# A decoder layer's cross stage and feed-forward in one block, with 16 weight chunks made ternary during the cross stage

## The chip, the cores and the metric

The kernel runs on one core of one Trainium2 chip. The metric is the device time of one execution in microseconds (us). The engines are named as in the profile: PE (TensorE, matmuls), PEld (its weight loads), DVE (VectorE), ACT (ScalarE), POOL (GpSimd) and SP, whose queue issues nearly all DMAs. Each engine runs its own instructions in order; engines wait for each other on semaphores.

## What is computed

One decoder layer on 16 x 64 tokens of width 512, in float32: an int4-quantised attention with rope, a cross attention with a linear (softmaxed-key, softmaxed-query) form, and a gated feed-forward with ternary weights, each followed by a residual and a layer norm. The two last parts are what the change touches:

```python
def cross(q, k, v, Wq, Wk, Wv, Wo, bo, g):
    qh, kh, vh = (project(a, W) for a, W in ((q, Wq), (k, Wk), (v, Wv)))     # 8 heads of 64
    qh = softmax(qh, axis=-2) * SCALE
    kh = softmax(kh, axis=-1)
    context = einsum('bhdn,bhen->bhde', kh, vh)
    out = einsum('bhde,bhdn->bhen', context, qh)
    out = einsum('bcn,oc->bon', out, Wo) + bo
    return out / max(norm(out, axis=1), 1e-12) * g * sqrt(64)

def bitlinear(x, w, scale):
    thr = mean(abs(w)) * 0.7
    return einsum('bsd,od->bso', x, sign(w) * (abs(w) > thr) * scale)

def ffn(x, ...):                                            # 512 -> 2048 -> 512
    return bitlinear(silu(bitlinear(x, gate_w, ..)) * bitlinear(x, up_w, ..), down_w, ..)
```

## The kernel before

Tokens are cut into 8 tiles of 128 rows. Four blocks follow each other, and every engine meets the others between two blocks: `prepare_block`, `attention_block`, `cross_block` and `ffn_block`.

`cross_block` (from L867). Every engine goes through the same list of slots, n = 0 to 76. The first 64 (`ALL`) are 8 slots for each of 8 tiles, s = n % 8 being the place in the tile: one slot projects and softmaxes a 128 x 512 piece of keys and of queries. The other work is laid into the slots with a lag. In a slot PE does `ql` (L1026), `kl` (L1003) for the next slot, `gm` (L1058), the transposes `trk` (L1068) and `trp` (L1075, for the piece three slots back), and in two of eight slots the 8 matmuls into `nb` at L1087. DVE does `k_neg` (L1148), `q_rcp` (L1152), `k_bias` (L1156), `q_max` (L1160), `p_q` (L1163), `q_sum` (L1172), and at s = 2 and 6 `m_sb` (L1184), which waits for L1087. DVE's `q_rcp` of slot n waits until POOL has scaled a piece (L1313, "norm" below) in slot n-1, and PE's `trp` waits for the same norm. POOL also subtracts for the splits at s = 1 and 5 (L1301, L1305).

The later stages of a tile are spread over the slots of the two tiles behind it (L877 to L879, first number of each pair); for the last tile, behind which nothing comes, a second number gives slots after 64:

```python
    LATE = 13
    ATTEND, SQUARE, NORM, SPREAD, REST, ADD, STATS, SCALE, LAST = ((3, 3), (7, 4), (8, 5), (11, 7), (12, 8), (13, 9),
                                                                   (14, 10), (15, 11), (16, 12))
    ROOT = (9, 6)
```

ATTEND is PE's L1014 (16 matmul records for a tile), SQUARE ACT's L1278 and L1279, NORM PE's L1100, ROOT POOL's power and copy (L1322, L1325), SPREAD PE's L1108, REST DVE's L1200, ADD POOL's L1332, STATS and SCALE DVE's L1205 to L1212 with POOL's L1337, LAST POOL's L1342, which writes the tile's rows `x2_rows`. Thus LAST of tile j stands at s = 0, and ROOT of tile j at s = 1, of later tiles. Both are there in tiles 3 to 7.

`ffn_scales` (L1124 to L1141, DVE, with a transpose and a matmul on PE at L1033 and L1036) works on the scale tables after slot 64.

The feed-forward weights come as 48 chunks of 128 x 512 float32 through a ring `raw` of 8 places. `compare` (L854, on POOL) makes `below`, `quantise` (L862, on DVE) makes the ternary bf16 chunk from `raw` and `below`. The cross block loads the first 8 chunks after tile 0 (L988), and makes the first 4 (`EARLY`) ternary on DVE, both operations, in its last slots. The other 44 are made in `ffn_block`, with `compare` on POOL.

`ffn_block` (L1346). PE first transposes 4 pieces of the rows of tiles 0 to 3 (L1403, a "turn"; ACT and DVE split the result in two float16 parts, L1502 and L1451), then does 32 units of 8 gate and 8 up matmuls (L1414), 16 units for each half of the tokens, then the down matmuls (L1427). Between units 3 and 12 stand the four turns of the second half. ACT does Silu (L1511) and `h_hi` (L1514), DVE `h` (L1459) and `h_lo` (L1463) of a unit. Each of the 8 output tiles is then normed (L1468 to L1479) and stored.

Of the kernel before, what the change touches and what calls it, by code (L numbers as in the profile page):

```python
# [23 lines left out]
P = 128  # L24
# [812 lines left out]
RAW = 8  # L837
EARLY = 4
# [28 lines left out]
def cross_block(nc, ins, keep, x1_dram):  # L867
# [3 lines left out]
    half_of = keep["half_of"]  # L871
    wq_scale, k_scale, c_inv = xf[:, 0:1], xf[:, 6:7], xf[:, 5:6]
# [4 lines left out]
    LATE = 13  # L877
    ATTEND, SQUARE, NORM, SPREAD, REST, ADD, STATS, SCALE, LAST = ((3, 3), (7, 4), (8, 5), (11, 7), (12, 8), (13, 9),
                                                                   (14, 10), (15, 11), (16, 12))  # L879
    ROOT = (9, 6)  # L880
    with ExitStack() as ctx:
# [4 lines left out]
        x_res = sb("x_res2", [P, D], F32)  # L886
        u = sb("u", [P, XH * XD], F32)
        wv = sb("wv", [XD, XH * XD], F32)
        wo = sb("wo", [XD, XH * XD], F32)
# [3 lines left out]
        e_k = sb("e_k", [P, 2, D], F32)  # L893
        p_q = sb("p_q", [P, NQ, D], F32)
# [28 lines left out]
        inverse = sb("inverse", [P, 1], F32)  # L923
        kl = ps("kl", [P, 2, D], F32)
# [5 lines left out]
        nb = ps("nb", [P, D], F32)  # L930

# [6 lines left out]
        m = {name: sem("x_" + name) for name in names}  # L938
        m["ct_in"] = [sem("x_ct_in0"), sem("x_ct_in1")]
# [11 lines left out]
        def schedule(eng, slot):  # L951
            for n in range(ALL + LATE):
                slot(n // SLOTS, n % SLOTS, n)

        @block.sync
        def _(sp):
# [29 lines left out]
            tile(0)  # L986
            for q in range(RAW):
                sp.dma_start(keep["raw"][:, q, :], ffn_chunk(ins, q)).then_inc(keep["raw_in"][q], 16)  # L988
            for i in range(1, TILES):
                tile(i)  # L990
            residual_rows(TILES - 1)
            sp.wait_ge(m["tables_in"], 48)
            for q in range(RAW):
                sp.wait_ge(keep["raw_in"][q], 16)

        @block.tensor
        def _(pe):
# [21 lines left out]
            def slot(i, s, n):  # L1019
# [14 lines left out]
                if isinstance(n, int) and n == ALL + 3:  # L1034
                    pe.wait_ge(m["s_done"], 4)
                    nc.tensor.matmul(kl[:, 0, 0:1], keep["ones"][0:1, :], smx[:], start=True, stop=True  # L1036
# [41 lines left out]
                if t == 2 and live(n, NT, ALL):  # L1078
                    if isinstance(n, int) and n == NT + 2:
                        pe.wait_ge(m["u_done"], 1)  # L1080
                    pe.wait_ge(m["g_copied"], seq)
# [29 lines left out]

            key_logits(0)
            schedule(pe, slot)

        @block.vector
        def _(dve):
            nc.vector.memset(half8[:], -0.5).then_inc(m["half8_set"], 1)
            gate_s, up_s, down_s = keep["gate_s"], keep["up_s"], keep["down_s"]

            def ffn_scales(step):  # L1120

                if step == 0:
# [6 lines left out]
                    nc.vector.tensor_scalar(speak[:], speak[:], TINY, None, ALU.max).then_inc(m["s_done"], 1)  # L1129
                if step == 2:  # L1130
                    dve.wait_ge(m["s_across"], 1)
                    nc.vector.tensor_reduce(smx[:], kl[0:1, 0, 0:P], AX.X, ALU.max).then_inc(m["s_done"], 1)
                if step == 4:
                    dve.wait_ge(m["s_across"], 2)
                    nc.vector.tensor_scalar(power[:].bitcast(I32), kl[:, 0, 0:1].bitcast(I32), EXP_BITS, None,
# [7 lines left out]
            def slot(i, s, n):  # L1143
# [45 lines left out]
                if isinstance(n, int) and n >= ALL:  # L1189
                    ffn_scales(n - ALL)  # L1190
# [22 lines left out]
                if 4 <= n - ALL < 4 + EARLY:  # L1213
                    compare(nc, dve, nc.vector, keep, n - ALL - 4)
# [428 lines left out]
```

## Time and profile before

| | |
|---|---|
| median of three runs | 1027.92 us (1026.1 to 1028.17) |
| profiled execution, its own time | 1029.62 us |
| its span, first to last instruction | 1027.7 us |
| busy: PE, DVE, ACT, POOL | 930.8, 772.6, 627.4, 508.9 us |
| mean granted clock of TensorE | 0.972 of full speed |

From the timeline: the cross stage starts with its first split at 584.5 us, slot 64 is reached at about 820 us, the last rows of the cross stage are ready at 849.1 us, and the feed-forward's first gate matmul is at 853.5 us. A tile of the middle of the cross stage takes 29.7 us.

### The profile page before, as it was taken

To read this page: it belongs to the slowest core of one execution; us is meant where nothing else is said; L and a number is where in the kernel's file an instruction comes from. 1 tells how busy PE (TensorE), PEld (TensorE's weight loads), DVE (VectorE), ACT (ScalarE), POOL (GpSimd) and SP (SyncE) were. 2 spreads that over 40 slices of the span, in tenths; PEclk is the share of its full clock that TensorE was granted. 3 is DMA by queue.
4 is the path that set the end of the run, shared out by engine and by line. 5 is a ranking of instruction groups with operands and counts; after the bars stand their busy time and mean duration, and the time that the engine had idled before them with its cause. 6 is when DMAs were issued, how large, how long until landed. Compare 5 with 4: busy or idle time off the path is not lost. (4 is left out here: it accounts for less than half of the span.)

```text
span 1027.7 us, 24340 instructions
## 1 busy us (share of the span) xinstructions
PE 930.8 (91%) x9038; PEld 613.0 (60%) x9038; DVE 772.6 (75%) x1495; ACT 627.4 (61%) x1598; POOL 508.9 (50%) x420
## 2 busy tenths in 40 slices
PE   0559999999999999999999599999999949999997
PEld 0557767767777777777776155555555534444443
DVE  6679989999668777867676288888888846866544
ACT  2367878878666666666666278888888714343200
POOL 1458878878622233222322144557765569964000
PEclk9889999999999999999999789999999978999999
DMA  8745555453212232213101131111100004431011
GB/s 323 242 146 168 159 196 156 162 156 84 66 43 83 86 119 86 91 31 119 43 12 33 42 108 42 33 42 38 41 32 28 16 10 127 140 93 52 1 41 41
DMA packets 46803, 90.74 MB, mean 88 GB/s; under 512 B 6048, under 2 KB 12064, under 8 KB 46688
## 3 DMA queue, kind: packets, MB, share of 16 engines
q1 hardware_dynamic: 45008, 87.76, 26.9%
q8 instruction: 73, 1.20, 0.5%
q10 hardware_dynamic: 1680, 1.44, 0.4%
q14 instruction: 42, 0.34, 0.1%
HBM read 84.82 MB, written 4.36 MB: 87 GB/s over the span
## 5 line engine op out<-in xcount | busy, mean ns | idle before, releaser
L462 PE MATMUL pj<-keep_xt_hi,keep_weights 128*128 128x128 f16 x2560 | 234.2, 222 | 27.5 <-PEq L68 11.8
L462 PEld LDWEIGHTS pj<-keep_xt_hi,keep_weights 128*128 128x128 f16 x2560 | 197.8, 99 | 48.2 <-issue 41.7
L462 PE MATMUL pj<-keep_xt_lo,keep_weights 128*128 128x128 f16 x1280 | 225.8, 222 | 0.0
L815 POOL TENSOR_TENSOR rot<-by_cos,by_sin 128x640 f32<-128x640 f32 x64 | 108.4, 1694 | 234.7 <-DVE by_sin L569 234.7
L532 PE MATMUL oacc<-keep_weights,c_hi 128*128 128x512 f16 x512 | 153.4, 381 | 2.5 <-DVE c_lo L678 2.5
L742 ACT ACTIVATE by_sin<-pj 64x256 f32<-64x256 f32 (+1 forms) x256 | 110.6, 432 | 40.2 <-PE pj L462 35.2
L462 PEld LDWEIGHTS pj<-keep_xt_lo,keep_weights 128*128 128x128 f16 x1280 | 127.1, 99 | 0.0
L767 ACT ACTIVATE probs<-probs,neg_max 128x64 f32<-128x64 f32 x256 | 85.9, 336 | 28.4 <-DVE neg_max L658 23.8
L1313 POOL TENSOR_TENSOR p_q<-p_q,q_rcp 128x512 f32<-128x512 f32 x64 | 66.8, 1043 | 67.1 <-DVE q_rcp L1152 63.2
L532 PE MATMUL oacc<-keep_weights,c_lo 128*128 128x512 f16 x256 | 97.5, 381 | 0.0
L854 POOL TENSOR_SCALAR keep_below<-keep_raw,keep_thr 128x512 bf16<-128x512 f32 x44 | 78.6, 1797 | 25.9 <-DVE keep_ternary L862 25.2
L532 PEld LDWEIGHTS oacc<-keep_weights,c_hi 128*128 128x128 f16 x512 | 46.0, 98 | 49.1 <-DVE c_lo L678 3.1
L678 DVE TENSOR_TENSOR c_lo<-pv,c_hi 128x512 f16<-128x512 f32 x64 | 43.7, 683 | 40.2 <-ACT c_hi L776 39.9
L567 DVE TENSOR_TENSOR by_cos<-pj,keep_cos 128x256 f32<-128x256 f32 (+1 forms) x128 | 61.8, 483 | 13.2 <-ACT by_sin L742 13.2
L569 DVE TENSOR_TENSOR by_sin<-by_sin,keep_sin 128x256 f32<-128x256 f32 (+1 forms) x128 | 69.3, 541 | 0.0
L1252 ACT ACTIVATE e_k<-kl,k_bias,keep_xfac 128x512 f32<-128x512 f32 x64 | 49.9, 780 | 30.6 <-DVE k_bias L1156 30.4
L688 DVE TENSOR_TENSOR qk_lo<-rot,qk_hi 128x640 f16<-128x640 f32 x64 | 63.7, 995 | 1.5 <-ACT qk_hi L784 1.4
L1514 ACT ACTIVATE h_hi<-h 128x512 f16<-128x512 f32 x32 | 20.2, 630 | 65.0 <-DVE h L1459 65.0
L776 ACT ACTIVATE c_hi<-pv 128x512 f16<-128x512 f32 x64 | 38.0, 594 | 34.4 <-PE pv L545 33.6
L805 POOL TENSOR_TENSOR keep_weights<-keep_ffn_in,keep_weights 128x512 f16<-128x512 f32 x30 | 42.8, 1427 | 19.9 <-ACT keep_weights L729 19.2
L471 PE MATMUL pj<-keep_weights,keep_xt_hi 128*128 128x128 f16 x512 | 51.5, 223 | 0.0
L824 POOL TENSOR_TENSOR probs<-probs,rcp 128x256 f32<-128x256 f32 x64 | 46.8, 732 | 9.4 <-DVE rcp L671 9.4
(216 smaller groups left out, 2412.1 us busy)
## 6 DMA issues: line engine op xcount, KB each, us to landing
keep_weights<-in_w_int SPq DMA_DIRECT2D x28, 640.0 KB, 5.5
keep_raw<-in_ffn_w SPq DMA_DIRECT2D x48, 256.0 KB, 2.7
keep_ffn_in<-scale_scratch SPq DMA_DIRECT2D x30, 256.0 KB, 3.5
keep_ffn_in<-in_ffn_w SPq DMA_DIRECT2D x24, 256.0 KB, 3.7
keep_wqk_lo<-scale_scratch SPq DMA_DIRECT2D x15, 256.0 KB, 4.2
keep_x_out<-scale_scratch SPq DMA_DIRECT2D x14, 256.0 KB, 3.2
keep_wqk_hi<-in_ffn_w SPq DMA_DIRECT2D x12, 256.0 KB, 3.6
keep_wqk_lo<-in_ffn_w SPq DMA_DIRECT2D x12, 256.0 KB, 4.2
```

Of the source, the lines that this page charges most:

```text
L462: last = nc.tensor.matmul(pj[:, out:out + HD], w[:, g, k, at:at + HD], xs[:, k * P:(k + 1) * P], start=(k == 0 and part == 0), stop=(k == ...
L471: last = nc.tensor.matmul(pj[:, V_AT:V_AT + HD], xs[:, k * P:(k + 1) * P], w[:, g, k, QK:PC], start=(k == 0 and part == 0), stop=(k == KT ...
L532: last = nc.tensor.matmul(o_ps(t), cs[:, m % 2, cols], w[:, g, h, PC:WC], start=(g == 0 and h == 0 and part == 0), stop=(g == GROUPS - 1 a ...
L567: nc.vector.tensor_tensor(by_head(by_cos[:, a:b]), by_head(pj[:, at:at + b - a]), cos[:, None, :].to_broadcast(shape), ALU.mult)
L569: last = nc.vector.tensor_tensor(by_head(by_sin[:, a:b]), by_head(by_sin[:, a:b]), sin[:, None, :].to_broadcast(shape), ALU.mult)
L688: nc.vector.tensor_tensor(qk_lo[:], rot[:], qk_hi[:], ALU.subtract).then_inc(qk_split, 1)
L742: nc.scalar.activation(by_sin[to:to + HALF, a:b], pj[of:of + HALF, at:at + b - a], ACT.Copy).then_inc(swapped, 1)
L767: last = nc.scalar.activation(probs[:, cols], probs[:, cols], ACT.Exp, bias=neg_max[:, h:h + 1], accum_out=psum_row[:, h:h + 1])
L815: nc.gpsimd.tensor_tensor(rot[:].rearrange("p (b h q) -> p h b q", b=2, h=GH + 1), by_cos[:].rearrange("p (h b q) -> p h b q", h=GH + 1, b=2),
L854: on.tensor_scalar(keep["below"][:, q % BELOW, :], keep["raw"][:, q % RAW, :], keep["thr"][:, 3 + matrix:4 + matrix], None, ALU.is_lt).the ...
L1252: nc.scalar.activation(e_k[:, s % 2, :], kl[:, n % 2, :], ACT.Exp, bias=k_bias[:], scale=k_scale, accum_out=z_k[:, b, t:t + 1]).then_inc(m ...
L1313: nc.gpsimd.tensor_tensor(p3, p3, q_rcp[:, :, None].to_broadcast([P, XH, XD]), ALU.mult).then_inc(m["q_normed"], 1)
```

## The change

`cross_block` and `ffn_block` become one block, `cross_ffn_block`. All engines go through the slots to n = 64. From there each slot of the tail stands behind a piece of the feed-forward: slots 65 to 68 behind the four first turns, slots 69 to 77 behind the units 0 to 8. The last tile's stages after SQUARE's and ATTEND's move one slot later. The turns of the second half stand behind the units 9, 11, 13 and 14. The feed-forward's tiles are laid over tiles of the cross stage that are no longer read (with a wait each, once), its PSUM tiles over the cross stage's.

`EARLY` becomes 16: at s = 0 and 4 of each of the 8 tiles POOL does one `compare`, at s = 1 and 5 DVE one `quantise`. The first 8 chunks are loaded ahead of tile 0's rows, two more behind each tile. The rest is made ternary one chunk in each of units 0 to 8, two in 9 to 15, one in each of 16 to 24. `ffn_scales` moves to slots 10 to 12, on `nb` instead of `kl`.

```diff
-EARLY = 4
+EARLY = 16
-    LATE = 13
-    ATTEND, SQUARE, NORM, SPREAD, REST, ADD, STATS, SCALE, LAST = ((3, 3), (7, 4), (8, 5), (11, 7), (12, 8), (13, 9),
-                                                                   (14, 10), (15, 11), (16, 12))
-    ROOT = (9, 6)
+    ATTEND, SQUARE, NORM, SPREAD, REST, ADD, STATS, SCALE, LAST = ((3, 4), (7, 5), (8, 6), (11, 8), (12, 9), (13, 10),
+                                                                   (14, 11), (15, 12), (16, 13))
+    ROOT = (9, 7)
+    LATE = 14
+    SLOTS_IN_TURNS = 1 + KT
+    turn_after = {9: 0, 11: 1, 13: 2, 14: 3}
+    def made_by(n):
+        return min(CHUNKS, EARLY + min(n, 9) + 2 * min(max(n - 9, 0), HT - 9) + max(n - HT, 0))
...
         def schedule(eng, slot):
-            for n in range(ALL + LATE):
+            for n in range(ALL + 1):
+                slot(n // SLOTS, n % SLOTS, n)
+        def late_slot(slot, n):
+            if n < ALL + LATE:
                 slot(n // SLOTS, n % SLOTS, n)
...
+            def raw_in(q):
+                reached(sp, keep["raw_used"], q - RAW + 1)
+                sp.dma_start(keep["raw"][:, q % RAW, :], ffn_chunk(ins, q)).then_inc(keep["raw_in"][q % RAW], 16)
...
                 if i > 0:
                     residual_rows(i - 1)
+                for q in range(RAW + 2 * i, RAW + 2 * i + 2):
+                    raw_in(q)
...
-                if isinstance(n, int) and n == ALL + 1:
+                if n == SLOTS + 3:
                     pe.wait_ge(m["s_done"], 3)
-                    nc.tensor.transpose(kl[0:1, 0, 0:P], speak[:], ident[:]).then_inc(m["s_across"], 1)
+                    pe.wait_ge(m["m_scaled"], 2)
+                    nc.tensor.transpose(nb[0:1, 0:P], speak[:], ident[:]).then_inc(m["s_across"], 1)
...
             key_logits(0)
             schedule(pe, slot)
+            for k in range(KT):
+                turn(0, k)
+                late_slot(slot, ALL + 1 + k)
+            for n in range(NB * HT):
...
+                reached(pe, f["silu_done"], n - 1)
+                project(w_gate, gp[n % 2], b, j, f["gate"], 2 * j)
+                reached(pe, f["h_done"], n - 1)
+                project(w_up, up_ps[n % 2], b, j, f["up"], 2 * j + 1)
+                late_slot(slot, ALL + SLOTS_IN_TURNS + n)
+                if b + 1 < NB and j in turn_after:
+                    turn(b + 1, turn_after[j])
...
-                if isinstance(n, int) and n >= ALL:
-                    ffn_scales(n - ALL)
+                if SLOTS + 2 <= n <= SLOTS + 4:
+                    ffn_scales(n - SLOTS - 2)
+                if s in (1, 5) and live(n, 0, ALL):
+                    quantise(nc, dve, keep, 2 * i + b)
...
-                if 4 <= n - ALL < 4 + EARLY:
-                    compare(nc, dve, nc.vector, keep, n - ALL - 4)
-                    quantise(nc, dve, keep, n - ALL - 4)
...
             schedule(dve, slot)
+            for k in range(KT):
+                split_low(k)
+                late_slot(slot, ALL + 1 + k)
+            for n in range(NB * HT):
+                for q in range(made_by(n), made_by(n + 1)):
+                    quantise(nc, dve, keep, q)
+                hidden(n)
+                late_slot(slot, ALL + SLOTS_IN_TURNS + n)
+                if n in turn_after:
+                    split_low(KT + turn_after[n])
...
                     nc.gpsimd.tensor_tensor(p3, p3, q_rcp[:, :, None].to_broadcast([P, XH, XD]),
                                             ALU.mult).then_inc(m["q_normed"], 1)
+                if s in (0, 4) and live(n, 0, ALL):
+                    compare(nc, pool, nc.gpsimd, keep, 2 * i + s // NT)
```

## Rows read from the trace of the kernel before

**Rows 1.** Chain that ended last, in time: start us, us, engine, tile, line

```profile
851.91 1.73 PE tx L1403 x8
853.64 1.41 PE gp L1414 x6
...
855.66 1.73 PE up_ps L1414 x8
...
867.74 0.44 PE tx L1403 x4
...
966.18 48.36 PE dn L1427 x224
```

**Rows 2.** Table by stretches: us; busy PE, PEld, DVE, ACT, POOL; clock; DMA share; GB/s

```profile
720.00:760.00 40.00, 38.60 (x282) 22.89 (x280) 34.53 (x79) 32.67 (x66) 25.53 (x23) 1.00 0.12 37
...
820.00:830.00 10.00, 6.78 (x57) 4.83 (x55) 4.63 (x19) 4.74 (x9) 6.87 (x6) 1.00 0.00 0
830.00:840.00 10.00, 4.68 (x28) 2.73 (x24) 5.80 (x11) 1.27 (x2) 4.23 (x3) 0.81 0.07 26
840.00:850.00 10.00, 2.67 (x11) 2.40 (x12) 3.40 (x11) 0.00 (x0) 7.57 (x7) 0.50 0.00 0
```

**Rows 3.** Timeline of the tail, 821 to 833 us: start, us, engine, line

```profile
821.77 0.60 ACT L1264 ACTIVATE e_t<-trk 128x512 f32<-128x512 f32 x1
822.03 0.63 PE L1075 MATMUL trp<-keep_ident,p_q 128*128 128x128 f32 x4 [1.18 <-POOL p_q L1313]
822.50 0.95 PE L1100 MATMUL nb<-keep_half_of,sq 128*128 128x2 f32 x8
...
825.06 1.66 POOL L1322 TENSOR_TENSOR rn<-ss,half 128x8 f32<-128x8 f32 x1
...
826.00 1.06 PE L1087 MATMUL nb<-u,g_t 128*128 128x128 f32 x8
...
828.62 3.65 PE L1014 MATMUL ob<-p_t,m_sb 128*64 128x512 f32 x16
...
832.21 1.16 PE L1108 MATMUL nb<-keep_ident,rn_wide 128*128 128x128 f32 x8
```

**Rows 4.** Timeline of POOL in slots 0 to 2 of a middle tile

```profile
733.07 2.08 POOL L1342 TENSOR_SCALAR keep_x_rows<-z,mv,rstd 128x512 f32<-128x512 f32 x1
735.31 1.05 POOL L1313 TENSOR_TENSOR p_q<-p_q,q_rcp 128x512 f32<-128x512 f32 x1 [0.16 <-ACT cs L1231]
...
741.20 1.04 POOL L1313 TENSOR_TENSOR p_q<-p_q,q_rcp 128x512 f32<-128x512 f32 x1
```

**Rows 5.** Timeline of PE in slot 3 of the same tile

```profile
742.90 0.60 PE L1075 MATMUL trp<-keep_ident,p_q 128*128 128x128 f32 x4
```

**Rows 6.** The compare's and the quantise's own lines: ns min/median/max

```profile
L854 POOL TENSOR_SCALAR keep_below<-keep_raw,keep_thr x44: 1557/1780/2070, 849.8 to 952.0; 128x512 bf16<-128x512 f32 x44
...
L862 DVE SCALAR_TENSOR_TENSOR keep_ternary<-keep_raw,keep_thr,keep_below x48: 737/745/1636, 834.6 to 964.9; 128x512 bf16<-128x512 f32 x48
```

**Rows 7.** Timeline of DVE: waits in tile 1 and in a middle tile (741)

```profile
631.07 0.69 DVE L1160 TENSOR_REDUCE q_max<-ql 128x8 f32<-128x512 f32 x1 [0.19 <-PE ql L1026]
...
634.65 0.69 DVE L1160 TENSOR_REDUCE q_max<-ql 128x8 f32<-128x512 f32 x1 [0.73 <-PE ql L1026]
...
637.59 0.86 DVE L1184 TENSOR_TENSOR m_sb<-nb,r_k 64x256 f32<-64x256 f32 x2 [0.84 <-PE nb L1087]
...
741.07 0.86 DVE L1184 TENSOR_TENSOR m_sb<-nb,r_k 64x256 f32<-64x256 f32 x2 [0.94 <-PE nb L1087]
```

**Rows 8.** Timeline of DVE: the scale tables' operations, first, third, fifth and last

```profile
821.21 0.84 DVE L1124 TENSOR_TENSOR both_s<-keep_gate_s,keep_up_s 128x16 f32<-128x16 f32 x1
...
822.29 0.15 DVE L1129 TENSOR_SCALAR s_peak<-s_peak 128x1 f32<-128x1 f32 x1
...
828.73 0.16 DVE L1135 TENSOR_SCALAR power<-kl 128x1 int32<-128x1 int32 x1 [0.47 <-PE kl L1036]
...
829.26 0.48 DVE L1141 TENSOR_SCALAR keep_down_s<-keep_down_s,power 128x512 f32<-128x512 f32 x1
```

More of the change, by code:

```diff
@@ L930, in cross_block @@
         nb = ps("nb", [P, D], F32)
+        tx, gp, up_ps, dn = kl, (ql, trk), (gm, trp), (ob, nb)
         names = ("x_in", "c_in", "xr_in", "x_split", "c_split", "x_hi_done", "c_hi_done",
@@ L938, in cross_block @@
         m = {name: sem("x_" + name) for name in names}
+        names = ("x_turned", "x_hi", "x_split", "gate", "up", "silu_done", "h_done", "h_hi", "h_split", "down",
+                 "unscaled", "residual", "chain", "rstd_done", "y_done")
+        f = {name: sem("f_" + name) for name in names}
+        stored = [sem(f"f_stored{half}") for half in range(2)]
         m["ct_in"] = [sem("x_ct_in0"), sem("x_ct_in1")]
@@ L1110, in slot, with turn @@
                     last.then_inc(m["rb_done"], 1)
+            def turn(b, k):
+                n = b * KT + k
+                if k == 0:
+                    pe.wait_ge(m["y_done"], BT * (b + 1))
+                if n == 0:
+                    pe.wait_ge(m["k_exped"], ALL)
+                reached(pe, f["x_split"], n - 1)
+                for t in range(BT):
+                    last = nc.tensor.transpose(tx[:, n % 2, t * P:(t + 1) * P],
+                                               x2_rows[:, b * BT + t, k * P:(k + 1) * P], ident[:])
+                last.then_inc(f["x_turned"], 1)
@@ new lines, in project @@
+            def project(w, o, b, j, done, chunk):
+                if b == 0:
+                    pe.wait_ge(keep["raw_used"], chunk + 1)
+                for k in range(KT):
+                    if j == 0:
+                        pe.wait_ge(f["x_split"], b * KT + k + 1)
+                    for part, xs in enumerate((xt_hi, xt_lo)):
+                        last = nc.tensor.matmul(o[:], w[:, j, k * P:(k + 1) * P], xs[:, b, k, :],
+                                                start=(k == 0 and part == 0), stop=(k == KT - 1 and part == 1))
+                last.then_inc(done, 1)
@@ new lines, in down @@
+            def down(b, t):
+                n = b * BT + t
+                if n == 0:
+                    pe.wait_ge(m["squared"], TILES)
+                    pe.wait_ge(m["attended"], TILES)
+                reached(pe, f["unscaled"], n - 1)
+                for j in range(HT):
+                    if t == 0:
+                        pe.wait_ge(f["h_split"], b * HT + j + 1)
+                    if n == 0:
+                        pe.wait_ge(keep["raw_used"], FIRST_DOWN + j + 1)
+                    for part, hx in enumerate((h_hi, h_lo)):
+                        last = nc.tensor.matmul(dn[n % 2][:], hx[b][:, j, t * P:(t + 1) * P], w_down[:, j, :],
+                                                start=(j == 0 and part == 0), stop=(j == HT - 1 and part == 1))
+                last.then_inc(f["down"], 1)
@@ L1115, in _ @@
+            for b in range(NB):
+                for t in range(BT):
+                    down(b, t)
         @block.vector
@@ new lines, in _ @@
+            schedule(dve, slot)
+            for k in range(KT):
+                split_low(k)
[7 more added lines that the diff above has]
+                    split_low(KT + turn_after[n])
+            for n in range(TILES):
+                finish(n)
@@ L1525, in _ @@
+            for k in range(KT):
+                late_slot(slot, ALL + 1 + k)
+            for n in range(NB * HT):
+                for q in range(made_by(n), made_by(n + 1)):
+                    compare(nc, pool, nc.gpsimd, keep, q)
+                late_slot(slot, ALL + SLOTS_IN_TURNS + n)
+            for n in range(TILES):
+                pool.wait_ge(f["chain"], 3 * n + 3)
+                reached(pool, f["y_done"], n)
                 nc.gpsimd.tensor_tensor(rstd[:], veps[:], keep["neg_half"][:], ALU.pow
-                                        ).then_inc(m["rstd_done"], 1)
+                                        ).then_inc(f["rstd_done"], 1)
```

299 lines of the change are left out of this document (111 added, 188 removed).

## The prediction

> **What bounds the kernel now.** I read the chain of waits first. From 851.9 us on it holds PE alone: units of 1.73 us gate and 1.73 us up (3.46 us) and, once 32 units are through, the down matmuls [rows 1]. Nothing else matters there, so whatever lets the first unit start earlier moves the end by as much, and work put on DVE, ACT or POOL beside the units is free as long as PE never waits for it. The table by stretches comes second. In a middle part of the cross stage PE is busy 38.6 of 40 us, DVE 34.5, ACT 32.7, POOL 25.5; in the 30 us from 820 to 850 PE is busy for 6.78, 4.68 and 2.67 of 10, and the granted clock falls to 0.81 and then to 0.50, the lower of its two levels (1.2 of 2.4 GHz) [rows 2]. That stretch is the last tile's chain of small stages with nothing under it. It is what the change fills. Third, the timeline of one tile of the cross stage, engine by engine, because 16 compares and 16 quantises go into it and there PE, DVE and POOL bind in turn.
>
> **The tail, worked out.** I lay PE's new order over the old times. Slot 64 is as before: `trp` at 822.03, then the NORM matmuls of tile 6 at 822.50, PE free at about 823.4 [rows 3]. A turn is 0.44 us of PE [rows 1], its ACT copy 0.60 us, as `e_t`'s [rows 3]. Then:
> - turn 0 ends at 823.9, its ACT copy at 824.7. ACT's `p_t` copy stands behind that copy and ends at 825.3, so slot 65's `trp` runs to 826.0, some 1.3 us later than before.
> - turn 1 ends at 826.5, ACT's copies for it and for slot 66 at 827.65, `trp` at 828.4, and the `nb` matmuls (1.06 us [rows 3]) at 829.3.
> - turn 2 ends at 829.7. SPREAD of tile 6 must wait for DVE's `m_sb` (0.86 us [rows 7]) until 830.2 and takes 1.16 us [rows 3]: 831.4. POOL's power for it (1.66 us [rows 3]) is over by 829.1.
> - turn 3 ends at 831.8, ATTEND of the last tile (3.65 us [rows 3]) at 835.4. The first unit starts there; its four splits are ready at 833.1.
>
> Before, the first gate ended at 855.66, as if the unit had begun at 853.93 without its waits [rows 1]. The difference is 18.5 us. PE still has the last tile's NORM and SPREAD to do between units, 1.0 + 1.2 us. All in all **16.3 us are gained**. Bounds: 18.5 if those two fall in PE's gaps, and 13 if each of the four turns makes PE wait for one more copy of 0.6 us and the clock is half for the 1.2 us SPREAD.
>
> Do the late slots hold PE up? Gate n waits for Silu of unit n-2, up n for `h` of unit n-2, so each engine may be about a unit behind. ACT has 0.7 + 0.6 us in a unit plus 1.35 us for the squares in unit 0; NORM waits for these after unit 1 and they are there 0.7 us earlier. Should ACT load a table for the squares (1.3 us), PE waits 0.6 us. DVE has 0.75 + 0.7 + 0.75 us in a unit and under 1 us of a late slot. POOL has one compare of 1.78 us [rows 6] and at most 2.3 us, and the ROOT of the last tile is done 3 us before SPREAD asks. LAST is in unit 8, the turn that reads it behind unit 9. Cost: 0 to 1 us, taken as 0. The queue of SP: the last `x_res` transfer is behind a compare's release only in slots long past; the three DMA-issuing waits (`raw_used`) that SP now has per tile stand behind the residual rows, and the next transfer of the next tile waits for PE of slot s = 1 anyway. Eight chunks ahead of tile 0's rows delay these by some 4 us, against a need some 18 us later: 0.
>
> **The compares on POOL.** In tiles 3 to 7 POOL is back to back from slot 0 to slot 2: LAST from 733.07, norm 735.31, then splits and ROOT, and the norm of slot 2 from 741.20 to 742.24, with only 0.16 us idle ahead of the 735.31 norm [rows 4]. PE's `trp` of slot 3 wants that norm at 742.90 [rows 5], so there is 0.66 us of room. A compare at s = 0 puts 1.78 us (median of 44) and 0.06 us of gap ahead of it [rows 6]: 1.84 - 0.16 - 0.66 = 1.02 us late. `trp`, four of the attend matmuls, SPREAD and the next `ql` follow directly on PE, and nothing later in the tile gives it back, since PE is then the bound for four slots. Five tiles: **5.1 us lost**. Bounds from the shortest and the longest compare (1.56, 2.07): 4.0 and 6.6 us; below, if DVE or ACT would have been late by then anyway, 0. In tiles 0 to 2 and at s = 4 of all tiles POOL waits 1.6 us or more after the norm, and the compare fits.
>
> The shortest compare (1557 ns) is one beside which DVE mostly read PSUM, and the quantises spread from 737 to 1636 ns [rows 6]. The Trainium skill (GPSIMD Engine Reference, Key points) says that GpSimd shares its SBUF interfaces with VectorE and contends with instructions of two SBUF inputs, as the quantise is; by that rule, which the spread of the rows agrees with, compares at s = 0 would take the short time, and the loss would be 4.0 instead of 5.1 us, while quantises under a POOL operation would be longer.
>
> **The quantises on DVE.** One is 0.745 us [rows 6]. Behind slot 1 DVE goes on to slot 2, at whose end it waits 0.94 us for `nb` [rows 7]; `nb` hangs on `p_q` of slot 1 and on ACT, both ahead of the quantise. Behind slot 5 DVE waits 0.73 us for `ql` and 0.84 us for `nb`, shown for tile 1 and repeated in all later tiles [rows 7]. Cover 0.94 and 1.57 us against 0.745: free, and 1.18 us would be too. Without the cover they are 16 x 0.745 = 11.9 us. The exception is slot 1 of tile 0, after which DVE has no wait for four slots: **0.7 us lost** (0 to 0.75).
>
> **The scale tables.** In the old tail they cost nothing that the sum has not counted. In slots 10 to 12 they add on DVE 822.44 - 821.21 = 1.23 us, about 0.28, and 829.74 - 828.73 = 1.01 us [rows 8], 2.5 us. PE waits in slot 11 for the first part, ahead of `gm`, 1.2 to 1.5 us. Against it DVE has 0.19 + 0.73 + 0.84 us of waits in slots 13 and 14 [rows 7], of which the quantise takes 0.745: 1.0 us. **1.5 us lost** (0.5 to 2.5).
>
> **What leaves the feed-forward** (16 compares and quantises instead of 4, its block start) lies beside PE and gives nothing more.
>
> **Sum:** -16.3 + 5.1 + 0.7 + 1.5 = -9.0 us. The profiled execution of 1029.62 us (span 1027.7) would become 1020.6; it lies 1.7 us over the median of the runs shown, and against that median, 1027.92, I forecast **1018.9 us**. What can be told from no change is 0.2%, 2.1 us.
>
> **The rivals.**
> - *The compares are hidden, or nearly.* For it: POOL is busy only 25.5 of 40 us [rows 2], and everything in the ring of waits moves together; a steady pattern may settle elsewhere. Against it: the back to back rows [rows 4]. Then -16.3 + 2.2 = -14.1: 1013.8 us. Chance 0.15.
> - *The late slots hold PE.* In-order ACT, DVE and POOL each stand at a wait for the last tile's chain while PE's next unit needs Silu, `h` or a ternary chunk behind it; the likeliest place is POOL, where ROOT waits for DVE's `ss` of unit 1 and compares are queued behind. It decides from one unit (3.46 us) of lag on. One such round trip costs about a unit, so 1022.4, with the turns' upper bound 1025. Chance 0.15.
> - *Slower: the waits of DVE are no cover.* If DVE, busy 34.5 of 40 us, is itself what PE's `nb` and `ql` are late for, each quantise goes on the path: 11.9 us instead of 0.7, and with 5.1 and 1.5 of the others the loss is 18.5 against 16.3: 1030.1 us. It decides where more than 0.61 us of each of 16 quantises shows (16.3 - 5.1 - 1.5 = 9.7 us). For it: DVE has the highest sum of any engine but PE, and in slots 3 to 5 of tile 0 no wait. Against it: the waits of 0.7 to 0.9 us in both places. Chance 0.08.
> - *The tail doesn't overlap as drawn*, because the turns and the copies alternate on ACT at the slots' pace, and half is gained: 8 - 7.3, no change, 1027. Chance 0.05.
>
> **How the numbers follow.** Forecast 0.57, rivals 0.15, 0.15, 0.08, 0.05. The forecast with its bounds (gain 13 to 18.5, loss 5 to 10) spans 1014 to 1023. With the first rival below and the second above, the range is 1012.5 to 1025; what is left out is the last two rivals and some of the ends. Faster by over 0.2%: the forecast and the first two, 0.86; within: 0.06; slower: 0.08.
>
> **What would show it.** Right: first gate matmul at about 843 us (835.4 + 7.3), 18 us between slot 64 and it at most, no gap on PE from there to the last down matmul, granted clock 1.0 through it; the tile's period 29.7 us in tile 2 and 30.7 in tiles 3 to 7, with PE or DVE waiting for POOL's norm in slot 3; m_sb's wait at s = 2 shortened from 0.94 to 0.2 us. Wrong: a period of 31.2 us or more (quantises on the path), or 29.7 (compares hidden); PE waits in units 0 to 8 for `h`, Silu or `keep_ternary`; a first gate later than 20 us after slot 64.

## The result, and the profile after

| | before | after |
|---|---|---|
| median of 7 runs each | 1028.17 us | 1024.48 us |
| ratio, 95% interval | | 0.9955, 0.9936 to 0.9973 |
| profiled execution, its span | 1027.7 us | 1021.9 us |
| mean granted clock | 0.972 | 0.977 |

The change makes the kernel faster by 0.45% (2.8 to 6.6 us), where 9 us were forecast. Repeated later on other executions it was 0.9969 (0.9952 to 0.9986), some 3.2 us.

In the traces I read four stages. The first stage's code is the same in both kernels, yet the cross stage starts at 584.5 us in the profile of before and at 579.9 in that of after; over all the profiles its start lies anywhere from 579.9 to 584.6. So 4.6 of the 5.8 us between the two spans say nothing of the change, and I count from the first split on.

| us | before | after, first profile | after, repeated | forecast change | measured change (repeated) |
|---|---|---|---|---|---|
| first split to slot 64 (NORM of tile 6) | 238.0 | 245.6 | 245.4 | +7.3 | +7.4 |
| slot 64 to the first gate matmul | 31.0 | 14.8 | 12.7 | -18.1 to -18.5 | -18.3 |
| first gate to the last output operation | 171.8 | 179.1 | 179.1 | +2.2 | +7.4 |
| sum | 440.8 | 439.5 | 437.3 | -9.0 | -3.5 |

Two stages came out as worked out. The third didn't: there PE was to have no gap. The 14.8 us of the first profile are the tail at the lower granted clock; see "The clock in the tail" below.

The busy times and slices of the page of after:

```profile
PE 929.5 (91%) x9038; PEld 613.7 (60%) x9038; DVE 767.8 (75%) x1491; ACT 628.0 (61%) x1598; POOL 514.5 (50%) x424
...
PE   0559999999999999999999599999999989899997
...
PEclk9879999999999999999999789999999989999999
```

The hole of the tail is nearly closed (PE and PEclk never below 8 there), but a second 8 stands two slices later, in the feed-forward. The table by stretches of after, which answers to [rows 2]:

```profile
720.00:760.00 40.00, 37.94 (x276) 22.46 (x272) 35.74 (x80) 31.51 (x65) 28.07 (x25) 1.00 0.17 56
820.00:830.00 10.00, 7.73 (x55) 6.24 (x52) 4.80 (x14) 5.83 (x11) 4.94 (x5) 0.74 0.00 0
830.00:840.00 10.00, 8.13 (x51) 5.17 (x49) 4.32 (x8) 4.05 (x6) 5.68 (x5) 0.92 0.00 0
...
870.00:880.00 10.00, 7.13 (x34) 3.24 (x32) 5.67 (x11) 3.40 (x6) 5.17 (x4) 0.97 0.29 80
880.00:890.00 10.00, 10.00 (x45) 4.84 (x44) 6.98 (x10) 2.90 (x5) 10.00 (x7) 0.86 0.33 101
```

From 870 to 880 PE lacks 2.9 of 10 us. The waits of PE from the first gate on are only two:

```profile
PE kl L1167 <- POOL keep_x_rows L1524: 2.9, 1, 2.9
PE ql L1178 <- DVE fxt_lo L1324: 1.0, 1, 1.0
```

`kl` is now also the PSUM tile of the turns, so the first line is turn 0 of the second half, waiting for the last tile's rows. PE around it, from its timeline:

```profile
876.34 0.38 PE L1178 MATMUL trp<-fxt_lo,keep_ternary 128*128 128x512 f16 x1
879.59 1.12 PE L1167 MATMUL kl<-keep_ident,keep_x_rows 128*128 128x128 f32 x4 [2.87 <-POOL keep_x_rows L1524]
880.50 0.63 PE L1178 MATMUL ql<-fxt_hi,keep_ternary 128*128 128x512 f16 x1
...
882.97 0.38 PE L1178 MATMUL ql<-fxt_hi,keep_ternary 128*128 128x512 f16 x1
...
906.22 0.39 PE L1178 MATMUL ql<-fxt_hi,keep_ternary 128*128 128x512 f16 x1 [1.05 <-DVE fxt_lo L1324]
```

Behind the wait of 2.87 us PE is at the lower clock: granted 0.50 from 880 to 882 us. Six gate matmuls take 2.47 us (880.50 to 882.97) instead of 6 x 0.216 = 1.30, and the turn 0.91 us to the next matmul where 0.50 was measured at full clock; 1.6 us together. These 1.6 us and the 2.9 us aren't losses that stand for themselves, though. The last row above is PE at the last split of the second half, 65.9 us after the first gate (906.22 - 840.32). It is at 65.9 us as well in the repeated profile, in `turns_late`, where PE doesn't wait for the rows, and in `fill_only`, where PE ran at the full clock behind them. DVE doesn't wait for PE between LAST and that split. So what sets the stage is how late DVE brings the split, and PE's waits and its low clock ahead of it only share out the time. Why the rows are late shows in the timelines of DVE and, below it, of POOL:

```profile
863.81 0.74 DVE L1307 SCALAR_TENSOR_TENSOR y<-o_sb,keep_g,nb 128x512 f32<-128x512 f32 x1
...
871.06 0.69 DVE L1312 BATCH_NORM_STATS2 stats<-z 128x6 f32<-128x512 f32 x1
...
872.31 0.75 DVE L1332 SCALAR_TENSOR_TENSOR g_t<-trp,keep_up_s,fold 128x512 f32<-128x512 f32 x1
...
874.59 0.16 DVE L1319 TENSOR_TENSOR veps<-veps,mv 128x1 f32<-128x1 f32 x1
877.00 0.75 DVE L862 SCALAR_TENSOR_TENSOR keep_ternary<-keep_raw,keep_thr,keep_below 128x512 bf16<-128x512 f32 x1 [2.25 <-POOL keep_below L854]
```

```profile
864.64 1.71 POOL L1514 TENSOR_TENSOR z<-y,keep_x_out 128x512 f32<-128x512 f32 x1 [2.46 <-DVE y L1307]
866.33 3.09 POOL L854 TENSOR_SCALAR keep_below<-keep_raw,keep_thr 128x512 bf16<-128x512 f32 x2
874.83 0.57 POOL L1519 TENSOR_TENSOR rstd<-veps,keep_neg_half 128x1 f32<-128x1 f32 x1 [5.41 <-DVE veps L1319]
875.39 1.57 POOL L854 TENSOR_SCALAR keep_below<-keep_raw,keep_thr 128x512 bf16<-128x512 f32 x1
876.95 2.59 POOL L1524 TENSOR_SCALAR keep_x_rows<-z,mv,rstd 128x512 f32<-128x512 f32 x1
879.52 6.33 POOL L854 TENSOR_SCALAR keep_below<-keep_raw,keep_thr 128x512 bf16<-128x512 f32 x4
```

POOL and DVE hold each other up in turn. POOL stands 2.46 us for `y` and 5.41 us for `veps`, and the compares behind these waits start late; DVE then stands for the compare (2.25 us here; six such waits, 8.1 us), and does `h` and the next late stage behind it. On DVE a late stage of slot 69 + n is also behind `hidden(n)`, which can't begin before PE has ended up(n): `h` of unit 7 began at 872.31, PE having ended that unit at 869.65, and `veps` behind it at 874.59. POOL then had the root, a compare and the 2.59 us of LAST to do. So LAST, "in unit 8", ended at 879.54, when PE had been through unit 9 for 3 us. The four compares in one piece from 879.52 are the debt that is paid next. DVE, which waits for the first of them, then makes two chunks in each of units 9 to 14 and needs 3.9 us for such a unit (its `h` of unit 9 begins at 883.90, that of unit 14 at 903.42), against 3.46 us of a unit on PE; the last split is behind that.

The cross stage, POOL in slots 0 to 2 of the same middle tile as [rows 4] (`queries_keys` is the buffer that `p_q` is a part of):

```profile
732.33 1.57 POOL L854 TENSOR_SCALAR keep_below<-keep_raw,keep_thr 128x512 bf16<-128x512 f32 x1
733.88 2.08 POOL L1524 TENSOR_SCALAR keep_x_rows<-z,mv,rstd 128x512 f32<-128x512 f32 x1
735.92 1.04 POOL L1493 TENSOR_TENSOR queries_keys<-queries_keys,q_rcp 128x512 f32<-128x512 f32 x1
737.05 1.49 POOL L1481 TENSOR_TENSOR cs<-keep_c_raw,cs 64x512 f16<-64x512 f32 x1
...
742.16 1.04 POOL L1493 TENSOR_TENSOR queries_keys<-queries_keys,q_rcp 128x512 f32<-128x512 f32 x1
```

and DVE and PE beside it, which answer to [rows 5 and 7]:

```profile
736.46 1.05 DVE L862 SCALAR_TENSOR_TENSOR keep_ternary<-keep_raw,keep_thr,keep_below 128x512 bf16<-128x512 f32 x1
...
740.46 0.86 DVE L1289 TENSOR_TENSOR m_sb<-nb,r_k 64x256 f32<-64x256 f32 x2
...
743.31 0.20 DVE L1257 RECIPROCAL q_rcp<-q_sum 128x8 f32<-128x8 f32 x1 [1.27 <-POOL queries_keys L1493]
```

```profile
743.26 0.66 PE L1120 MATMUL trp<-keep_ident,queries_keys 128*128 128x128 f32 x4 [0.94 <-POOL queries_keys L1493]
```

POOL is back to back from the compare to the second norm, the norm ends too late for `trp` of slot 3, and DVE's wait for `nb`, 0.94 us before, is gone. The period of tiles 3 to 7 is 30.87 us against 29.72.

### The profile page after: what moved, and what is told of

Same layout as the page of the kernel before. It is cut to its first block and busy times, and to the rows that moved or that the text cites. A ratio compares the mean times of both kernels' runs of the same rounds, so it can differ in the third digit from the quotient of the medians.

```text
span 1021.9 us, 24336 instructions
## 1 busy us (share of the span) xinstructions
PE 929.5 (91%) x9038; PEld 613.7 (60%) x9038; DVE 767.8 (75%) x1491; ACT 628.0 (61%) x1598; POOL 514.5 (50%) x424
## 5 line engine op out<-in xcount | busy, mean ns | idle before, releaser
L1493 POOL TENSOR_TENSOR queries_keys<-queries_keys,q_rcp 128x512 f32<-128x512 f32 x64 | 66.7, 1042 | 52.3 <-DVE q_rcp L1257 50.5
L1407 ACT ACTIVATE queries_keys<-kl,k_bias,keep_xfac 128x512 f32<-128x512 f32 x64 | 49.9, 779 | 39.3 <-DVE k_bias L1261 39.0
L569 DVE TENSOR_TENSOR by_sin<-by_sin,keep_sin 128x256 f32<-128x256 f32 (+1 forms) x128 | 66.5, 519 | 0.0
L824 POOL TENSOR_TENSOR probs<-probs,rcp 128x256 f32<-128x256 f32 x64 | 50.1, 782 | 9.3 <-DVE rcp L671 9.2
L805 POOL TENSOR_TENSOR keep_weights<-keep_ffn_in,keep_weights 128x512 f16<-128x512 f32 x30 | 40.7, 1356 | 20.1 <-ACT keep_weights L729 19.4
L1120 PE MATMUL trp<-keep_ident,queries_keys 128*128 128x128 f32 x256 | 40.2, 281 | 11.1 <-POOL queries_keys L1493 5.8
```

Of the source, the lines that this page charges most:

```text
L569: last = nc.vector.tensor_tensor(by_head(by_sin[:, a:b]), by_head(by_sin[:, a:b]), sin[:, None, :].to_broadcast(shape), ALU.mult)
L1120: last = nc.tensor.transpose(trp[:, j * P:(j + 1) * P], p_q[:, (n - 3) % NQ, j * P:(j + 1) * P], ident[:])
L1493: nc.gpsimd.tensor_tensor(p3, p3, q_rcp[:, :, None].to_broadcast([P, XH, XD]), ALU.mult).then_inc(m["q_normed"], 1)
```

## The experiments

The changed kernel again and ten further kernels, each timed against the kernel before. Line numbers in the rows are those of the kernel shown. The table gathers their ratios and stages; "rows" is PE's wait at turn 0 for the last tile's rows.

| kernel | ratio (95% interval) | to slot 64 | to first gate | to the end | rows |
|---|---|---|---|---|---|
| before | 1 | 238.0 | 31.0 | 171.8 | none |
| repeated | 0.9969 (0.9952 to 0.9986) | 245.4 | 12.7 | 179.1 | 2.88 |
| turns_late | 0.9972 (0.9958 to 0.9985) | 245.6 | 17.1 | 179.1 | none |
| compares_ahead | 0.9950 (0.9933 to 0.9967) | 245.7 | 12.7 | 177.7 | 2.84 |
| compares_s34 | 0.9922 (0.9909 to 0.9935) | 240.0 | 15.8 | 179.1 | 2.9 |
| turns_late_ahead | 0.9921 (0.9894 to 0.9947) | 245.7 | 12.7 | 175.3 | none |
| merge_only | 0.9979 (0.9962 to 0.9996) | 239.6 | 15.9 | 185.3 | 5.13 |
| cross_only | 1.0078 (1.0054 to 1.0102) | 244.1 | 35.0 | 171.8 | none |
| one_per_unit | 0.9949 (0.9927 to 0.9971) | 245.7 | 14.8 | 177.8 | 2.88 |
| fill_only | 0.9948 (0.9930 to 0.9966) | 245.2 | 12.7 | 180.6 | 2.87 |
| all_mends | 0.9848 (0.9820 to 0.9876) | 239.9 | 13.6 | 173.2 | none |
| all_mends_fill | 0.9852 (0.9823 to 0.9880) | 239.9 | 12.7 | 173.2 | none |

**The changed kernel, repeated.**

> The changed kernel once more, for a second profile. Its first profile is 5.8 us shorter than the one of before, but 4.55 us of that lie ahead of the cross stage (its first split at 579.9 instead of 584.5 us), where no line differs. Theory 1, chance: the start of the cross stage moves by some us from run to run; here it lies anywhere from 579 to 586 us, while the stretch from there to the last DVE instruction stays at 439.5 us within 1. Theory 2, systematic (other placement of tiles): the cross stage starts at 580 us again. Time 1024.5 us by both.

The gain is there again, at 0.9969. The cross stage started at 583.8 us, so the early start of the first profile was chance. The stretch from there isn't the 439.5 us of the first profile but 437.3, and the difference is in the tail, which took 12.7 us, 2.1 less than in the first profile. The wait for the rows is 2.88 us, that for the last split 1.27.

**The turns later.**

```diff
-    turn_after = {9: 0, 11: 1, 13: 2, 14: 3}
+    turn_after = {11: 0, 12: 1, 13: 2, 14: 3}
```

> The first turn of the second half stands behind unit 11 instead of 9, the second behind 12. Theory (PE stands 3.0 us for the last tile's rows and then pays 1.65 us at half clock): both go, at most 0.6 us more wait for the last split; 4 to 4.7 us less than the changed kernel, 1020 us, and no wait of PE ahead of a transpose. Rival (DVE is behind anyway and the 3 us are only where it shows first): the wait comes back in front of the first gate of the second half, less than 1.5 us gained, 1023 us or more.

The wait for the rows goes, and the time doesn't: 0.9972, the stage still 179.1 us. In its place PE stands for `h`, in the trace of this kernel:

```profile
888.27 1.17 DVE L862 SCALAR_TENSOR_TENSOR keep_ternary<-keep_raw,keep_thr,keep_below 128x512 bf16<-128x512 f32 x1 [1.47 <-POOL keep_below L854]
889.81 1.17 DVE L862 SCALAR_TENSOR_TENSOR keep_ternary<-keep_raw,keep_thr,keep_below 128x512 bf16<-128x512 f32 x1 [0.37 <-POOL keep_below L854]
890.91 0.74 DVE L1332 SCALAR_TENSOR_TENSOR g_t<-trp,keep_up_s,fold 128x512 f32<-128x512 f32 x1
```

```profile
891.70 0.61 PE L1178 MATMUL trp<-fxt_hi,keep_ternary 128*128 128x512 f16 x1 [2.61 <-DVE g_t L1332]
```

PE had been waiting for the rows alone, but POOL's debt of compares stood right behind, and DVE's `h` behind that. The last split comes 65.9 us after the first gate as before (PE waits 1.4 us for it). The gain of 4 us that was expected wasn't there; the rival was right.

**The compares one unit ahead.**

```diff
-                for q in range(made_by(n), made_by(n + 1)):
+                for q in range(made_by(n + 1) if n else made_by(0), made_by(n + 2)):
                     compare(nc, pool, nc.gpsimd, keep, q)
```

> In the feed-forward POOL makes its compares one unit ahead of DVE's need, so that none is queued behind a late stage's wait. Theory (compares queued behind ROOT, ADD and the root of SCALE make DVE wait 8.1 us in units 2 to 10, which makes the last tile's chain late): DVE waits under 1 us for compares, the last rows come 2.5 us or more earlier, PE's wait of 3.0 us and its half clock shrink to under 1 us; 1020 to 1021 us. Rival (one stage per unit is what makes the rows late, whatever the compares do): rows under 1 us earlier, 1024 us.

DVE's waits for compares fall from 8.1 to 0.4 us and the wait for the last split is gone; 1.4 us of the stage. The rows are as late as before, 2.84 us, where they were expected 2.5 us earlier. The lines of POOL say why:

```profile
874.08 3.50 POOL L854 TENSOR_SCALAR keep_below<-keep_raw,keep_thr 128x512 bf16<-128x512 f32 x2
877.58 2.58 POOL L1524 TENSOR_SCALAR keep_x_rows<-z,mv,rstd 128x512 f32<-128x512 f32 x1
```

The compare waits had indeed made the chain late: without them `veps` comes 2.5 us after PE's end of unit 7 (872.83 and 870.30) instead of 4.9. But with the compares a unit ahead, those of unit 9, two of them, stand in front of LAST instead of one, and the root takes 1.01 us instead of 0.57. The gain on DVE was spent on POOL.

**Both together.**

> Both edits of the feed-forward at once: turns behind units 11 to 14, compares one unit ahead. Alone the later turns moved nothing (179.1 us from the first gate to the end, as before the edit), since a wait for `h` took the place of the wait for the rows; alone the earlier compares gave 1.4 us. Theory (two chains of like length end in those units: the last tile's rows, and the ternary chunks that DVE gets from POOL; taking away one shows the other): together they give 177.7 - 2.8 - 1.6 = 173.3 us from first gate to end, 5.8 us less than the changed kernel. Rival (POOL, with two compares of 1.85 us in a unit of 3.45 us, is too slow from unit 9 on whatever the order): 176 us or more, and PE waits for `h` between units 11 and 15.

Now the stage is 175.3 us, 3.8 less than in the changed kernel, and the ratio 0.9921. One wait of PE is left, in the gate of unit 16, for the split of the last turn. The four turns come in four units in a row while DVE makes two chunks in each:

```profile
901.00 0.39 PE L1178 MATMUL ql<-fxt_hi,keep_ternary 128*128 128x512 f16 x1 [1.91 <-DVE fxt_lo L1324]
```

The forecast for the two was 173.3 us. So the late rows and the late last split come from the same queues of DVE and POOL, and the two edits don't add up: 0 for the turns and 1.4 us for the compares alone, 3.8 for the two.

**The compare at s = 3 instead of s = 0,** and the quantise behind it at s = 4 instead of s = 1.

```diff
-                if s in (1, 5) and live(n, 0, ALL):
-                    quantise(nc, dve, keep, 2 * i + b)
+                if s in (4, 5) and live(n, 0, ALL):
+                    quantise(nc, dve, keep, 2 * i + s - NT)
...
-                if s in (0, 4) and live(n, 0, ALL):
+                if s in (3, 4) and live(n, 0, ALL):
                     compare(nc, pool, nc.gpsimd, keep, 2 * i + s // NT)
```

> In the cross stage the compares stand at s = 3 and 4, the quantises at s = 4 and 5; as many of each as before. Theory (POOL has no room at s = 0 to 2 of tiles 3 to 7, so a compare there delays the norm that slot 3 waits for): the tile's period goes from 30.86 back to 29.7 us, 5.7 us in five tiles, 1018.8 us. Rival (the quantises on DVE are the load): the period stays above 30.4 us, as two quantises now follow each other, and less than 2 us are gained.

The cross stage falls from 245.4 to 240.0 us and the period to 29.83, while the same 16 chunks are made. POOL and PE in the same slots of this kernel:

```profile
735.96 1.16 POOL L1481 TENSOR_TENSOR cs<-keep_c_raw,cs 64x512 f16<-64x512 f32 x1
...
740.73 1.04 POOL L1493 TENSOR_TENSOR queries_keys<-queries_keys,q_rcp 128x512 f32<-128x512 f32 x1
...
743.50 1.57 POOL L854 TENSOR_SCALAR keep_below<-keep_raw,keep_thr 128x512 bf16<-128x512 f32 x1
```

```profile
742.42 0.60 PE L1120 MATMUL trp<-keep_ident,queries_keys 128*128 128x128 f32 x4
```

`trp` of slot 3 waits for nobody. The cost was the place of the compare and its quantise, which the edit moves together, not their work, and of the 7.4 us of the cross stage 5.5 hang on it. The median fell by 3.9 us (1025.72 to 1021.78), less than the stage and less than the expected 5.7; in the profile the tail took 15.8 us, at the lower clock, but whether that holds for the other runs isn't shown.

**The two halves of the change, each alone.** `merge_only` is the changed kernel with 4 chunks in the cross stage, the others made two per unit; `cross_only` is the kernel before with 16.

```diff
-EARLY = 16
+EARLY = 4
...
-        return min(CHUNKS, EARLY + min(n, 9) + 2 * min(max(n - 9, 0), HT - 9) + max(n - HT, 0))
+        return EARLY + 2 * n if n < HT - 2 else max(FIRST_DOWN, min(CHUNKS, FIRST_DOWN + n - HT))
```

> The merge without the 16 chunks: 4 chunks are made in tiles 0 and 1 of the cross stage, the rest two a unit in units 0 to 13, then one a unit. Theory (the chunks cost the cross stage 5.7 us, but two chunks a unit beside the late stages don't fit DVE, which has 2 x 0.75 to 1.2 of quantises, 1.44 of h and a 0.7 wait for ACT in each unit): slot 64 is reached 240 us after the cross stage's start instead of 245.6, but PE waits for `h` in units 1 to 9 and first gate to end is 183 us or more; 1024 to 1027 us in all. Rival (DVE and POOL have room there): 179 us or less, 1019 us in all, and the 16 chunks in the cross stage are a loss.

```diff
-EARLY = 4
+EARLY = 16
...
-                if 4 <= n - ALL < 4 + EARLY:
-                    compare(nc, dve, nc.vector, keep, n - ALL - 4)
-                    quantise(nc, dve, keep, n - ALL - 4)
+                if s in (1, 5) and live(n, 0, ALL):
+                    quantise(nc, dve, keep, 2 * i + b)
...
+                if s in (0, 4) and live(n, 0, ALL):
+                    compare(nc, pool, nc.gpsimd, keep, 2 * i + s // NT)
```

> The kernel before, with its two blocks, but with the 16 chunks made in the cross stage as in the changed kernel; scale tables in the tail as before. Theory: tiles 3 to 7 take 30.86 us instead of 29.72, slot 64 comes 6 us later (244 us after the cross stage's start), the feed-forward, bound by PE, gives nothing back: 1034 to 1036 us. Rival (the period grows only in the merged block): 1029 to 1030 us.

The chunks alone, with the feed-forward as long as before (171.8 us), cost 0.78%, 8.0 us (5.6 to 10.5). In its profile the cross stage is 6.1 us longer and the tail 4.0, at a granted clock of 0.50 from 830 to 840 us against 0.81 [rows 2]. The merge alone gives 0.21%, 2 us. Its cross stage is only 1.5 us longer, but with two chunks in every unit from the first, POOL and DVE are behind from the start; PE's waits there:

```profile
PE kl L1167 <- POOL keep_x_rows L1524: 5.1, 1, 5.1
PE trk L1178 <- DVE keep_ternary L862: 1.7, 2, 0.9
PE ql L1178 <- DVE keep_ternary L862: 0.7, 1, 0.7
PE gm L1178 <- DVE u L1332: 0.5, 2, 0.2
PE trp L1178 <- DVE g_t L1332: 0.4, 1, 0.4
```

That is 8.4 us. The two halves aren't additive: the chunks cost 8 us without the merge and nothing with it (0.9979 without them, 0.9969 with them), and the merge is worth 2 us without the chunks and 11.2 us with them (1.0078 to 0.9969).

**One chunk in a unit,** instead of one up to unit 8 and two after.

```diff
-        return min(CHUNKS, EARLY + min(n, 9) + 2 * min(max(n - 9, 0), HT - 9) + max(n - HT, 0))
+        return min(CHUNKS, EARLY + n + (n > 10) + (n > 12))
```

> The changed kernel, with one weight chunk made in nearly every unit of the first half (two in units 10 and 12 only) in place of one up to unit 8 and two from unit 9 on. Theory (POOL is the engine that the late stages stand in): from unit 9 POOL no longer owes two compares, 3.7 us, in a unit of 3.46 us, so DVE's waits for compares, 8.1 us, fall under 2 us, but PE's stand for the last tile's rows, 2.9 us, stays, since LAST is in the same place: ratio 0.995 to 0.997, 1.4 us better than the changed kernel at most. Rival (the compares of units 9 and 10 are what makes the turn late): the stand of 2.9 us goes, and 4 to 5 us are gained.

The rows stay 2.88 us late and the wait for the last split is gone (177.8 us, 1.3 less), as the theory has it. Its number for DVE's waits for compares is wrong: they stay at 7.8 us. They arise up to unit 9, from late stages that POOL stands in, not from two compares in a unit. What the second chunk of a unit sets is how long DVE and POOL stay behind, and so whether the last split is late. The ratio, 0.9949, isn't to be told from the changed kernel's.

**The clock in the tail.** In the seven profiles of kernels with the changed kernel's tail the way from slot 64 to the first gate was 12.7 us three times and 14.8 to 17.1 four times. Where it was longer the granted clock had fallen; after, in pieces of 2 us:

```profile
820.00:822.00 2.00, 1.44 (x16) 1.03 (x12) 1.97 (x5) 1.09 (x3) 1.04 (x1) 1.00 0.00 0
...
824.00:826.00 2.00, 1.26 (x7) 1.29 (x8) 0.00 (x1) 1.08 (x3) 2.00 (x2) 0.71 0.00 0
826.00:828.00 2.00, 2.00 (x10) 1.79 (x10) 0.17 (x1) 0.00 (x0) 0.81 (x1) 0.50 0.00 0
```

Two kernels keep PE at work there with transposes that nobody reads, 8, 6 and 6 in slots 64 to 66:

```diff
+                if ALL <= n < ALL + 3:
+                    filler(8 if n == ALL else 6)
...
+            def filler(count):
+                pe.wait_ge(m["q_shifted"], ALL)
+                for _ in range(count):
+                    nc.tensor.transpose(ql[:, 0:P], keep["ones"][:], ident[:])
```

> The changed kernel with the same filling transposes and nothing else. Theory: the same gain of 1 to 3 us, ratio about 0.994 against 0.9955 to 0.997 without them; PE's 2.9 us stand for the last tile's rows in unit 11 stays. Rival: no gain, ratio 0.997 or above.

> The kernel with all mends, and in slots 64, 65 and 66 of the tail 8, 6 and 6 transposes of a constant into `ql`, which nobody reads, placed where PE waits for the norm. Theory: what the tail has above the 12.7 us of the undisturbed executions (13.6 with all mends, 14.8 to 17.1 in others) is the low clock after PE has stood; kept at work there, PE is granted the full clock from 820 to 840 us, slot 64 to the first gate is 12.7 us or less in the profile, and the time falls by the mean excess, 1 to 3 us, to about 1012. Rival: the chain of copies, not the clock, sets the tail: the stretch stays at 13.6 us or grows by the transposes' own 2 to 3 us, and the time is 1013.6 or up to 1016.

Both profiles have the full clock from 820 to 840 us and 12.7 us to the first gate. The stretches of `fill_only`:

```profile
820.00:830.00 10.00, 8.82 (x78) 6.50 (x75) 6.89 (x18) 6.12 (x13) 4.20 (x5) 1.00 0.17 56
830.00:840.00 10.00, 8.78 (x70) 6.73 (x71) 4.22 (x10) 5.30 (x9) 5.66 (x5) 1.00 0.00 0
```

The time doesn't follow: 0.9948 against 0.9955 and 0.9969, and 0.9852 against 0.9848. In `fill_only` the later stage is longer, 180.6 us. PE stayed at the full clock behind the wait for the rows there, and gained nothing by it: the last split came 65.9 us after the first gate all the same, was waited for 2.64 us instead of 1.05, and behind this wait the clock fell. The expected 1 to 3 us weren't there. Three of seven profiles without filling have the 12.7 us too, so two profiles can't say that the filling is what kept the clock up. The clocks of the timed runs point that way: the mean granted clock was 0.977 or more in all 11 runs of `fill_only`, and lower in 4 of 11 of `one_per_unit`, timed beside it, and in 4 of 12 of the repeated kernel, three of which took 1031 us. The medians don't show it.

**All mends:** the turns behind units 11 to 14, compares one unit ahead, one chunk in a unit, compares at s = 3.

> The changed kernel with the turns behind units 11 to 14, compares one unit ahead, the cross stage's compares at s = 3 and 4 with quantises at s = 4 and 5, and one chunk a unit except units 10 and 12 (two). Theory: 240 us to slot 64, 12.7 to 16 us to the first gate (by the granted clock), 173.3 us to the end: 426 to 429 us against 440.8 of before, 1015 to 1017 us. Rival (the gains overlap, as with the turns): 433 us or more, 1021 us.

0.9848 (0.9820 to 0.9876): 1013.61 us, 12 us faster than the changed kernel and 15.6 faster than the one before. The table of waits has none of PE from the first gate to the end; the stage is 173.2 us, 1.4 more than before the change.

## Why the prediction came out as it did

**The tail: right where the clock stayed up.** 12.9 us from slot 64 to the first gate were drawn (822.5 to 835.4), 12.7 measured at full clock, and the steps between agree too: SPREAD's end was drawn 8.9 us after slot 64 and came at 8.6. The forecast that the granted clock would be 1.0 there failed in the first profile (0.74 and 0.92); the lower bound of the gain counted half clock in SPREAD alone, and where the low clock came earlier it cost up to 4.4 us.

**The compares at s = 0 of tiles 3 to 7: right in mechanism and size.** 1.02 us a tile and 5.1 in all were worked out from the back to back rows [rows 4 and 5]; the period grew by 1.15 us, 5.7 in all, and moving the compare brought back 5.5. The rival "hidden" fell. The inner numbers were other ones. The compare took 1.57 us, the short time; but the split behind it took 1.49 instead of 1.16 us while DVE's quantise ran, and that quantise 1.05 instead of 0.745. With them: 1.57 + 0.33 - 0.16 - 0.66 = 1.08 us. The rule of the Trainium skill (GPSIMD Engine Reference, Key points) was right on both sides, the short compare and the long quantise; what it gave with the compare alone, 4.0 us in all, missed, because the contention only changed its place.

**The quantises and the scale tables: right.** `merge_only`, with the tables moved and no chunk made in tiles 2 to 7, has 1.5 us more in the cross stage; 2.2 were forecast for the two. The slower rival, quantises without cover (11.9 us), fell: `compares_s34` makes all 16 quantises, with the tables, for 1.9 us.

**"Do the late slots hold PE up? ... 0 to 1 us, taken as 0": this step failed.** It cost 5.5 us in the profile: PE stood 2.9 us for the rows, lost 1.6 at the lower clock behind that and stood 1.0 for the last split; with the forecast's 2.2 us for NORM and SPREAD it gives 7.7, against 7.4 measured. What bound was the last split, at 65.9 us whichever of the three PE spent its time on. I summed DVE's and POOL's work in a unit and found it under 3.46 us. That sum holds one chunk, as units 0 to 8 have. From unit 9 on there are two, and DVE took 3.9 us for a unit; I had left that out. In units 0 to 8 the sum was right and was the wrong question. I took LAST "in unit 8, the turn that reads it behind unit 9" as a unit of room. But a late slot on DVE stands behind `hidden(n)`, so it starts when PE is already in unit n + 1: SCALE's `veps`, in unit 7, began at 874.59, 4.9 us after PE had ended that unit (869.65). 2.4 of these came from the compares that DVE had waited for, as `compares_ahead` shows. Then LAST stands on POOL behind a compare, two with the compares ahead. There the room was used up by the order, not by the work. With both the compares ahead and one chunk in a unit (`all_mends`), LAST ends at 875.66 and PE is in unit 10 from 874.25 on, so a turn behind unit 9 would still have waited 1.4 us.

**The rival "the late slots hold PE" is what happened.** Its price was about one unit (3.46 us) and 1022.4 us; measured were 5.5 us in the profile and 1024.5 us, inside its upper bound of 1025 only because that added something else, the turns. I had named the right engine, and compares queued behind a POOL wait, but placed it at ROOT; ROOT's delay reached nobody, and the rows of LAST and the last split were what PE waited for. The 1024.5 us lie inside the range, at its upper end, because this rival had been taken into it. The forecast's own bounds reach 1024.9 (the smallest gain, 13, with the largest loss, 10) and not the 1023 that I wrote. That 1024.5 lies under that too is luck: neither bound was meant for waits of PE in the units.

**What leaves the feed-forward "gives nothing more": wrong in the merged block.** In `cross_only` it does give nothing, 171.8 us as before. But in `merge_only`, where the 12 chunks are made beside the late stages, PE waits 8.4 us and the stage takes 185.3 us instead of 179.1. How much of this is their number and how much that they come two in each unit isn't told apart.

## What to carry to other kernels

Where a chain of small stages is laid between the units of a busy stage, it isn't enough to add up each engine's work per unit, and that sum has to be made for every kind of unit, the fullest above all. Write down, for the one result that the busy engine waits for, which instruction stands ahead of each stage of its chain on its engine, and what that one waits for: a stage "in unit n" of an engine that follows the busy one comes out in unit n + 1 or n + 2.

Put the reader of such a result as late as it may stand, and the work that others wait for ahead of the waits for the chain, but not more of it than before in front of the chain itself; either alone can show little while the other is still there. If a later event comes at the same time in several kernels, here the last split at 65.9 us, the waits ahead of it are not the loss. And work added to an engine that is half idle goes into the slot after its critical operation, not ahead of it: the same 16 compares and quantises cost 7.4 us or 1.9, both with the scale tables.

## What the runs showed of the hardware that was not expected

- Of a DVE operation with two SBUF inputs and a POOL operation beside it, both or one are slowed. The quantise at 736.46 took 1.05 us instead of 0.745 and the split beside it 1.49 instead of 1.16. Beside compares the quantise took 1.17 us (860.67), and the two compares 3.25 instead of 3.14. The quantise that began with LAST (877.00) took its 0.75, and LAST, which `h_lo` overlapped too, 2.59 instead of 2.08.
- PE's clock after a wait of about 3 us isn't the same each time. After 2.87 us it ran at the lower level for the next 3.4 us in one profile and at the full one in another (`fill_only`), where it then fell after a wait of 2.64 us:

```profile
881.18 0.66 PE L1174 MATMUL kl<-keep_ident,keep_x_rows 128*128 128x128 f32 x4 [2.87 <-POOL keep_x_rows L1531]
881.68 0.38 PE L1185 MATMUL ql<-fxt_hi,keep_ternary 128*128 128x512 f16 x1
...
907.81 0.61 PE L1185 MATMUL ql<-fxt_hi,keep_ternary 128*128 128x512 f16 x1 [2.64 <-DVE fxt_lo L1331]
```

So PE may lose half as much again as the length of its wait, 2.87 + 1.6 us here. Whether the end moves by it depends on what PE waits for next: the 1.6 us were taken up by the wait for the last split, while the low clock behind that split in `fill_only` made the stage 1.5 us longer. In the tail, two profiles of the same kernel differ by 2.1 us (14.8 and 12.7), at granted clocks of 0.50 and 1.00 right behind slot 64.
